# A gated cross-attention and FFN block: opening reordered, shorter VectorE chains, TensorE kept busy at the seams

### Which function is being tuned?

```python
xn = layernorm(x)
txt_proj, feat_proj = ctx @ Ws, xn @ W
h = tanh(txt_proj[:, None] + feat_proj[:, :, None] + b)      # [2, 2048, 77, 512]
rho = h @ w + (1 - q_mask) * -1e30
att = softmax(rho); txt_h = att @ ctx
w_s, b_s = tanh(txt_h @ Wcw + bcw), tanh(txt_h @ Wcb + bcb)
x = x + tanh(g_xattn) * (w_s * xn + b_s)
xq = int8_fake_quant(layernorm(x))        # one scale for the whole tensor
h = int8_fake_quant(silu(xq @ wq_gate.T) * (xq @ wq_up.T))   # one scale again
x = x + tanh(g_ffn) * (h @ wq_down.T)
```

### What was edited?

`x` pairs 0 and 1 are loaded first, then the first column blocks of W and Ws, now from SP instead of ScalarE's queue, then the other pairs; ScalarE issues the text's load when pair 0 is in. TensorE transposes the first four tiles before the text. The text's copies and first bias go from VectorE to ScalarE. 1/sqrt takes 8 operations instead of 11 and the mean and variance 6 instead of 7, so the chain has 14 instead of 18. `EARLY` is 9: tokens 6 to 8 are taken from `feat` on quarters 0 and 1, and on quarters 2 and 3 by sums of VectorE (`late_sums`) and one in-place tanh. VectorE copies tiles 12 to 15 to `xnT` and quarters 2 and 3 to `feat`; the projection of quarter 2 is interleaved with the last four transposes. The spread of Wcw and Wcb goes to piece 18, the crow projection that uses it from 8 to 30, the masks to piece 82.

At the seam to gate/up the division is split into 28 and 4 columns with the first part ahead of `soft_last`; the gate is multiplied into `tgr` early; residual and scale chains lose operations (5 to 4 before the 1/sqrt), `beta` is taken ahead of the scale, alpha and beta are scaled in one operation, and the scale of the weights (`sgux`) has a semaphore of its own. `keep_warm` is put at both seams: 100 and 28, 12 and 60. The variance itself, no longer kept by the chain, is formed at piece 520.

```diff
-    EARLY = 6
+    EARLY = 9
...
-        CROW_AT = 8
+        SPREAD_AT, CROW_AT, MASK_AT = 18, 30, 82
         STATS_AT = {84 + 4 * i: i for i in range(BT)}
-        CHAIN_AT = {148 + 2 * k: k for k in range(3)}
+        CHAIN_AT = {148 + 2 * k: k for k in range(2)}
...
-            for g in range(BT // 2):
+            x_pair(0)
+            x_pair(1)
+            sp.dma_start(w_sb[:, :, 0:P], W.rearrange("(k p) e -> p k e", p=P)[:, :, 0:P]).then_inc(w_in[0], 16)
+            sp.dma_start(ws_sb[:, :, 0:P], Ws.rearrange("(k p) e -> p k e", p=P)[:, :, 0:P]).then_inc(ws_in[0], 16)
+            for g in range(2, BT // 2):
...
+            act.wait_ge(x_in[0], 32)
             act.dma_start(txt, ctx_in.rearrange("b t d -> t b d")).then_inc(text_in, 16)
-            act.dma_start(w_sb[:, :, 0:P], W.rearrange("(k p) e -> p k e", p=P)[:, :, 0:P]).then_inc(w_in[0], 16)
-            act.dma_start(ws_sb[:, :, 0:P], Ws.rearrange("(k p) e -> p k e", p=P)[:, :, 0:P]).then_inc(ws_in[0], 16)
...
-            def early_tanh(part):
+            def early_tanh(part, t0, t1):
...
+            act.wait_ge(txt_transposed, 1)
+            for h in range(2):
+                last = nc.scalar.activation(txtT[:, 2 * h:2 * h + 2, :],
+                                            bank(h)[:, 0:2 * B * T].rearrange("p (k n) -> p k n", k=2), ACT.Identity)
+            last.then_inc(txt_copied, 1)
             copy_feat_first(0)
-            for part in range(1, Q4):
-                for i in range(4 * part, 4 * part + 4):
-                    copy_first(i)
-                early_tanh(part - 1)
-                copy_feat_first(part)
-            early_tanh(Q4 - 1)
+            act.wait_ge(txt_projected, 1)
+            nc.scalar.activation(atxt[:, 0, :], bank(AB[0])[:, 0:B * T], ACT.Identity, bias=bcol[:, 0:1])\
+              .then_inc(atxt_ready, 1)
+            for i in range(4, 8):
+                copy_first(i)
+            early_tanh(0, 0, 6)
+            copy_feat_first(1)
+            early_tanh(1, 0, 6)
+            for i in range(8, 12):
+                copy_first(i)
+            early_tanh(0, 6, EARLY)
+            early_tanh(1, 6, EARLY)
+            early_tanh(2, 0, 6)
+            early_tanh(3, 0, 6)
+            act.wait_ge(late_sums, 3)
+            rest = ring[:, 6 * S:9 * S].rearrange("p (t r) -> p t r", t=3)[:, :, 1024:S]
+            nc.scalar.activation(rest, rest, ACT.Tanh).then_inc(tanh_done, 1)
...
+                    if m == 0:
+                        act.wait_ge(sgux_ready, 1)
...
+            def rsqrt_ops(o, a, t, q):
+
+                return [lambda: v.tensor_scalar(o.bitcast(i32), a.bitcast(i32), -0.5, float(0x5f3759df),
+                                                ALU.mult, ALU.add),
+                        lambda: v.tensor_tensor(t, o, o, ALU.mult),
+                        lambda: v.tensor_tensor(t, t, a, ALU.mult),
+                        lambda: v.scalar_tensor_tensor(q, t, -10.0 / 3.0, t, ALU.add, ALU.mult),
+                        lambda: v.scalar_tensor_tensor(o, q, 5.0, o, ALU.add, ALU.mult),
+                        lambda: v.tensor_tensor(t, o, o, ALU.mult),
+                        lambda: v.scalar_tensor_tensor(t, t, -0.5 * 0.375 ** 3, a, ALU.mult, ALU.mult),
+                        lambda: v.scalar_tensor_tensor(o, t, 1.5 * 0.375, o, ALU.add, ALU.mult)]
 
             def mean_rstd_ops(s):
...
-                        lambda: v.tensor_tensor(c, st[:, :, 2], st[:, :, 5], ALU.add),
-                        lambda: v.scalar_tensor_tensor(vr, c, 1.0 / D, a, ALU.mult, ALU.add),
-                        lambda: v.tensor_scalar(c, vr, EPS, None, ALU.add)] + rsqrt_ops(rs, c, a)
-
-            STAT = 7 + 2 + 3 * 3
+                        lambda: v.scalar_tensor_tensor(c, st[:, :, 2], D * EPS, st[:, :, 5], ALU.add, ALU.add),
+                        lambda: v.scalar_tensor_tensor(c, c, 1.0 / D, a, ALU.mult, ALU.add)] + rsqrt_ops(rs, c, a, q)
+
+            STAT = 6 + 8
...
-            dve.wait_ge(txt_transposed, 1)
-            v.tensor_copy(txtT[:, 0:2, :], bank(0)[:, 0:2 * B * T].rearrange("p (k n) -> p k n", k=2))
-            v.tensor_copy(txtT[:, 2:4, :], bank(1)[:, 0:2 * B * T].rearrange("p (k n) -> p k n", k=2))\
-             .then_inc(txt_copied, 1)
             first_stats(2, 4, 1)
-            text_bias(0)
             first_stats(4, BT // 2, 2)
-            dve.wait_ge(cols_ready, 1)
-            v.tensor_copy(wcb_bc, cwcol.unsqueeze(3).to_broadcast([P, 2, EC, P])).then_inc(wc_spread, 1)
-            dve.wait_ge(mask_in, 16 * (Q4 * KG + JT))
...
+            for i in range(12, BT):
+                dve.wait_ge(xnT_ready, i)
+                dve.wait_ge(xn_transposed, i + 1)
+                v.tensor_copy(xnT[:, :, i * P:(i + 1) * P], bank(TB[i % 2]).rearrange("p (k c) -> p k c", k=EC))\
+                 .then_inc(xnT_ready, 1)
+            for part in (2, 3):
+                dve.wait_ge(feat_ready, part)
+                dve.wait_ge(projected, part + 1)
+                move(feat[:, 0, part * 512:(part + 1) * 512], bank(FB[part % 2])).then_inc(feat_ready, 1)
+            dve.wait_ge(feat_ready, Q4)
+            dve.wait_ge(atxt_ready, 1)
+            for t in range(6, EARLY):
+                v.tensor_scalar(ring[:, t * S + 1024:(t + 1) * S], feat[:, 0, 1024:S], atxt[:, 0, t:t + 1], None,
+                                ALU.add).then_inc(late_sums, 1)
...
+                if p == SPREAD_AT:
+                    dve.wait_ge(cols_ready, 1)
+                    v.tensor_copy(wcb_bc, cwcol.unsqueeze(3).to_broadcast([P, 2, EC, P])).then_inc(wc_spread, 1)
+                if p == MASK_AT:
+                    masks()
...
+            def weighted_mean(first, last):
+                link(v.reciprocal(den[:, first:last], den[:, first:last]))
+                return v.tensor_tensor(num[:, :, first:last], num[:, :, first:last],
+                                       den[:, first:last].unsqueeze(1).to_broadcast([P, 2, last - first]), ALU.mult)
+
+            dve.wait_ge(soft_step, 3 * Q4 * B)
+            link(weighted_mean(0, TILES - Q4))
             soft_last()
             dve.wait_ge(soft_step, 3 * Q4 * B + 3)
-            link(v.reciprocal(den[:, :], den[:, :]))
-            v.tensor_tensor(num[:, :, :], num[:, :, :], den[:, :].unsqueeze(1).to_broadcast([P, 2, TILES]), ALU.mult)\
-             .then_inc(soft_done, 1)
+            weighted_mean(TILES - Q4, TILES).then_inc(soft_done, 1)
...
-            link(v.tensor_tensor(ta[:, :], gate_ws[:, 0, :], rstd[:, :], ALU.mult))
-            link(v.tensor_scalar(resA[:, :], ta[:, :], tg[:, 0:1], 1.0, ALU.mult, ALU.add))
-
-            link(v.tensor_tensor(resB[:, :], resA[:, :], resA[:, :], ALU.mult))
-            link(v.tensor_tensor(resB[:, :], resB[:, :], var[:, :], ALU.mult))
+            link(v.tensor_tensor(ta[:, :], gate_ws[:, 0, :], tgr[:, :], ALU.mult))
+            link(v.scalar_tensor_tensor(resB[:, :], ta[:, :], 1.0, var[:, :], ALU.add, ALU.mult))
+            link(v.scalar_tensor_tensor(resB[:, :], ta[:, :], 1.0, resB[:, :], ALU.add, ALU.mult))
             link(v.tensor_scalar(resB[:, :], resB[:, :], EPS, None, ALU.add))
-            for op in rsqrt_ops(alpha[:, :], resB[:, :], tb[:, :]):
+            for op in rsqrt_ops(alpha, resB[:, :], tb[:, :], resA[:, :]):
                 link(op())
-            link(v.tensor_tensor(alpha[:, :], alpha[:, :], resA[:, :], ALU.mult))
-
-            link(v.tensor_tensor(tb[:, :], mstd[:, :], alpha[:, :], ALU.mult))
+            link(v.scalar_tensor_tensor(alpha, ta[:, :], 1.0, alpha, ALU.add, ALU.mult))
+            link(v.tensor_tensor(tb[:, :], mstd[:, :], alpha, ALU.mult))
...
+                if turn == 1:
+                    link(v.scalar_tensor_tensor(beta, mean[:, :], -1.0, alpha, ALU.mult, ALU.mult))
...
-            link(v.tensor_scalar(alpha[:, :], alpha[:, :], gmax[:, 3:4], None, ALU.mult))
-            link(v.scalar_tensor_tensor(beta[:, :], mean[:, :], -1.0, alpha[:, :], ALU.mult, ALU.mult))
-            v.tensor_scalar(sgux[:, :, :], sgu[:, :, :], gmax[:, 2:3], None, ALU.mult).then_inc(alpha_ready, 1)
+            v.tensor_scalar(ab[:, :, :], ab[:, :, :], gmax[:, 3:4], None, ALU.mult).then_inc(alpha_ready, 1)
+            v.tensor_scalar(sgux[:, :, :], sgu[:, :, :], gmax[:, 2:3], None, ALU.mult).then_inc(sgux_ready, 1)
...
+            pe.wait_ge(cols_ready, 1)
+            keep_warm(60)
+            for i in range(4):
+                transpose_rows(x_first(i), i)
             pe.wait_ge(text_in, 16)
             for k in range(EC):
                 for bt in range(B):
                     last = nc.tensor.transpose(bank(k // 2)[:, col:col + T], txt[:, bt, k * P:(k + 1) * P],
                                                ident[0:T, 0:T])
             last.then_inc(txt_transposed, 1)
-            pe.wait_ge(cols_ready, 1)
-            keep_warm(60)
-            for i in range(4):
-                transpose_rows(x_first(i), i)
+            pe.wait_ge(w_in[0], 16)
+            project(0)
```

(24 more changed lines are left out.)

61 lines of the change are left out of this document (34 added, 27 removed).

### What does the profiler show before the change?

How to read it: one execution, slowest core, us unless ns; L and a number is a source line. 1 busy time by engine, 2 the same in 40 slices (tenths; PEclk the granted TensorE clock), 3 DMA queues, 4 the chain that set the end, 5 groups by cost and what they waited for, 6 DMA issues and landing times.

```text
span 1385.9 us, 16773 instructions
## 1 busy us (share of the span) xinstructions
PE 1114.8 (80%) x6868; PEld 348.3 (25%) x6891; DVE 1167.7 (84%) x1679; ACT 1258.5 (91%) x481; POOL 13.9 (1%) x32
## 2 busy tenths in 40 slices
PE   6887678788677787689798798796666659999898
PEld 5321112112111221122122122121111125444343
DVE  7788989986999989778989888777999948888767
ACT  3999999999999999999999999999999956665695
POOL 4000000000000000000000000000000000000000
PEclk9999899999888999899999999999998879999999
DMA  6000011100110001000000100000000013412196
GB/s 222 1 16 1 31 52 56 48 13 16 39 39 23 23 16 36 1 1 1 1 22 22 44 0 1 0 0 0 1 1 0 1 31 130 155 51 62 57 320 238
DMA packets 29872, 61.43 MB, mean 44 GB/s; under 512 B 3771, under 2 KB 5835, under 8 KB 29797
## 3 DMA queue, kind: packets, MB, share of 16 engines
q1 hardware_dynamic: 27840, 59.52, 13.1%
q10 hardware_dynamic: 1253, 0.85, 0.2%
q0 software_dynamic: 704, 0.01, 0.0%
HBM read 46.20 MB, written 14.16 MB: 44 GB/s over the span
## 4 chain that ended last, share of the span: by engine, by line
ACT 72%; PE 19%; DVE 8%; issue 1%; DMA 0%; SPq 0%; DVEq 0%
ACT big L497 71%; PE ps L1164 11%; PE ps L1182 6%; DVE big L687 4%; DVE bn L622 1%; PE ps L981 1%; PE ps L1130 1%; PE ps L1144 0%; DMA wgu<-in_x_dram 0%; PE ps L1040 0%; DVE wgu L630 0%; ACT big L469 0%; ACT big L455 0%; DVE block_sums L730 0%; DVE aux L724 0%
## 5 line engine op out<-in xcount | busy, mean ns | idle before, releaser
L497 ACT ACTIVATE big<-big 128x6144 f32<-128x6144 f32 (+2 forms) x205 | 1062.8, 5322 | 5.0 <-DVE big L687 5.0
L687 DVE TENSOR_SCALAR big<-big,atxt 128x2048 f32<-128x2048 f32 (+2 forms) x918 | 798.6, 922 | 130.2 <-PE ps L1035 117.0
L1035 PE MATMUL ps<-big,wslide 128*32 128x512 f32 x4312 | 613.1, 625 | 190.4 <-ACT big L497 186.9
L1035 PEld LDWEIGHTS ps<-big,wslide 128*32 128x32 f32 x4312 | 131.4, 112 | 611.4 <-ACT big L497 322.6
L1164 PE MATMUL ps<-aux,wgu 128*128 128x512 bf16 x664 | 149.5, 379 | 0.8
L981 PE MATMUL ps<-big,aux 128*128 128x512 f32 x256 | 140.3, 638 | 2.1 <-ACT big L455 2.1
L1040 PE MATMUL ps<-big,wslide 128*32 128x512 f32 x616 | 87.9, 685 | 43.3 <-ACT big L497 43.3
L542 ACT ACTIVATE aux<-ps,sgux 128x512 f32<-128x512 f32 x88 | 59.9, 686 | 56.8 <-PE ps L1164 55.9
L925 DVE SCALAR_TENSOR_TENSOR big<-ps,sgux,aux 128x512 f32<-128x512 f32 x88 | 65.9, 749 | 25.8 <-PE ps L1164 17.3
L1164 PEld LDWEIGHTS ps<-aux,wgu 128*128 128x128 bf16 x680 | 65.3, 98 | 73.4
L1182 PE MATMUL ps<-wd,wgu 128*128 128x512 bf16 x345 | 77.9, 386 | 3.4 <-DVE wgu L941 3.0
(11 more groups left out here) (153 smaller groups left out, 419.5 us busy)
## 6 DMA issues: line engine op xcount, KB each, us to landing
aux<-in_x_dram SPq DMA_DIRECT2D x96, 256.0 KB, 2.7
out_dram<-aux SPq DMA_DIRECT2D x32, 256.0 KB, 3.8
hidden_spill<-big SPq DMA_DIRECT2D x6, 768.0 KB, 5.5
big<-hidden_spill SPq DMA_DIRECT2D x6, 768.0 KB, 8.0
wgu<-in_x_dram SPq DMA_DIRECT2D x11, 256.0 KB, 7.0
aux<-in_L_ffn_w_gate_dram SPq DMA_DIRECT2D x11, 256.0 KB, 2.6
aux<-in_L_ffn_w_up_dram SPq DMA_DIRECT2D x11, 256.0 KB, 2.9
aux<-in_L_ffn_w_down_dram SPq DMA_DIRECT2D x4, 704.0 KB, 4.2
```

The source lines that it names most:

```text
L497: nc.scalar.activation(unit, unit, ACT.Tanh).then_inc(tanh_done, 1)
L687: v.tensor_scalar(ring[:, place(p)], src, atxt[:, e, bt * T + t:bt * T + t + 1], None, ALU.add).then_inc(sums_ready, 1)
L1035: last = mm(bank(k)[32 * part:32 * part + 32, :], wslide[:, e, 31 - g:63 - g], unit[:, part * 512:(part + 1) * 512], start=(e == 0 and g = ...
```

### How fast was the old version?

| | us |
|---|---|
| median of 3 runs | 1391.44 (1388.95 to 1392.56) |
| profiled execution | 1387.73 |
| its span, first to last instruction | 1385.9 |
| TensorE busy | 1114.8 |
| VectorE busy | 1167.7 |
| ScalarE busy | 1258.5 |

### What happened to the run time?

Run time went down by 0.57%.

| | before | after |
|---|---|---|
| median, 14 executions each, us | 1389.49 (1386.92 to 1392.57) | 1381.36 (1378.40 to 1385.78) |
| profiled execution, us | 1387.73 | 1385.78 |
| its span, us | 1385.9 | 1384.0 |
| mean granted clock in it | 0.958 | 0.957 |

The ratio is 0.9943 [0.9928, 0.9958]: 8.1 us faster by the medians. The forecast of 1381.4 meets the median almost to the digit, and that is partly luck, since two errors cancel: it was made from 1391.44 with a gain of 10.0, and in the longer series before's median is 1389.49 and the gain 8.1.

What follows compares the result with a forecast made beforehand. ScalarE's tanh, 71% of the span, bounds the kernel during its stream; gate/up and down matmuls bound the stages behind. 5.1 + 1.5 + 1.9 + 1.45 = 10.0 us off the median 1391.44 gives 1381.4, range 1377.5 to 1386.5.

Steps and rivals of the forecast that it cites:

- the forecast's case: Whole kernel: all four gains arrive, 10.0 us in sum, 1378 to 1385, chance 0.65.
- rival 1: Opening: TensorE's clock falls between 29.6 and 33.9, costing 4.6; opening gives 0.5, time 1386.0; chance 0.14.
- three signs of being wrong: x pair 2 landing after 12.9, a ScalarE gap at unit 3 or 4, or clock 0.50 anywhere in the opening.
- Opening, 5.1: Stretch before the tanh stream: unit 3 starts at 51.6 instead of 56.70, 5.1 us gained, bounds 2.5 and 6.5.
- the wait before unit 3: Opening: nine early tokens fill the ring, so VectorE's sums wait for scoring; 0.3 us to spare, at worst about 1.3.
- the gap: Opening: ScalarE waits 3.4 us before quarter 2's tanh, the one gap left.
- Rival 1's evidence against: Opening: TensorE's granted clock was 1.00 throughout in before's profile, held against a clock fall there.
- The chain, 1.5: Seam to gate/up: fewer link steps 0.8, smaller division 0.2, three operations becoming one 0.45; sum 1.5 us.
- Warm first rows, 1.9: Seam to gate/up: warming holds the clock, saving 1.3 on narrow matmuls and some 0.6 on transposes; bounds 0 and 2.2.
- Down, 1.45: Seam to down: 2.2 won back from half clock less 0.75 waiting for 60 warming matmuls; bounds -0.7 and 2.2.
- the loss at half clock: Seam to down: 25 matmuls took 7.68 us where 49 take 10.74, so 2.2 us lost.
- Moves costed at nothing: Tanh stream: moved masks, spread, crow projection and text load cost nothing; without VectorE's slack, up to 2 us.

Runs made afterwards that it cites:

- open_filled: After plus 30 warming matmuls between the transposes of tiles 9 and 10 and 40 after project(3): 1377.75 us, ratio 0.9912.
- before_filled: Before plus 40 warming matmuls behind its last projection, where TensorE waits 2.76 us: 1391.56 us, ratio 1.000.
- open_filled_again: The same kernel as open_filled, run a second time together with later kernels: 1378.79 us, ratio 0.9912.
- filled_oldloads: open_filled with before's load order, text and slices of W and Ws on ScalarE's queue beside x from the start: 1379.61 us, ratio 0.992.
- last_filled: open_filled with 140, 42 (gate/up) and 52 (down) seam matmuls, plus 28 before each of the last four long units' scores, 6 before the last two short: 1379.41 us.

### Why was the prediction right, and where it was not?

- **Median and sign: right**, as a mixture, and the closeness is luck. The times and mean clocks suggest that the executions up to 1379.75 are the forecast's case and those from 1383.8 rival 1's (1386.0); only the longest has a trace that shows it. The median lies between the groups. I gave one time to the likeliest case, where after takes both; the chance of 0.14 for rival 1 was far too low if six of fourteen are in that group. Two of the three signs of being wrong that the prediction named came true in the profiled execution: the clock at 0.50 in the opening, and a ScalarE gap at unit 3 (2.49).
- **Opening, 5.1.** With the clock held 4.85 in open_filled, 4.1 to 5.3 in the five profiles with that opening: the step held. Inside it terms were mis-sized. The first transposes start at 11.29 to 12.12 in the profiles with the new loads rather than 11.6; the wait before unit 3, "cost nothing, at worst about 1.3", cost 1.02; the gap was 3.27 (3.4). Without the clock 0.17. Rival 1's 0.5 is close to that by luck: its loss of 4.6 was for project(2) alone, which cost 2.9, and the second hole, which it didn't name, cost another 1.5. Of the 4.85, the order of the loads is about 1.8 and the nine tokens about 1.5, each known to half a microsecond; the rest, about 1.5, is left for the shorter chain and the moved copies, which no run separated.
- **Rival 1's evidence against, 1.00 over the whole opening before**, was the step that failed: before's TensorE had other holes, and before_filled shows that even its clock can fall. Nor does a reading of 1.00 prove full speed: the earlier trace rows gives 1.00 for all of 0 to 51.46 us, and yet the 60 warming matmuls of the earlier trace rows took 0.098 us each, which the prediction itself called cold, against 0.0558 at the second seam of after. The place, 29.6 to 33.9, was right.
- **The chain, 1.5**: 1.72 and 1.73 (after, open_filled).
- **Warm first rows, 1.9**: 1.63 where the clock holds, -0.5 in the profiled execution. The idle left in front of the maximum was 2.62, not 2.0, since the 100 matmuls took 5.75 us instead of 6.3; that this idle time is the cause is not shown: the same 2.62 (2.61) stood in the seven profiles with 100 and 28, and the clock held in three of them (open_filled, open_filled_again, filled_oldloads) and fell in four. The groups of 140 and 42 closed it, and the clock held in all three kernels that had them, too few to tell the two apart.
- **Down, 1.45**: 2.22. Two terms were mis-sized. One is the pitch of the warming matmuls: 3.35 / 60 = 0.0558 us in after, not 0.0625. The Trainium skill's page "TensorE: Matmul & The Clock Gate", section "Wait — 56ns, not 53.3ns?", which gives 55.6 ns, was right. The row that I preferred was a block of 24 in 1.50 us; TensorE's row for the 60 has 3.51, so each of the further 36 took (3.51 - 1.50) / 36 = 0.0558, and the count of 24 was too short to divide by. The first real matmul starts 3.68 after the maximum against 3.35: 0.33 late instead of 0.75. The other term is the loss at half clock, taken as 2.2: from the first real matmul to the end of the span it is 1384.0 - 1304.07 = 79.93 against 1385.9 - 1303.42 = 82.48, so 2.55.
- **Missed altogether**: the last scores. In the last units of the stream the same group of 24 matmuls takes now 2.78 and now 4.2 to 4.5 us, in before too, and whether the last 40 take 4.67 or 6.20 differs between executions of one kernel (open_filled and open_filled_again). The group before it sorts the profiles: behind a slow group TensorE is idle for 0.7 to 0.9 us and the last 40 are fast (five profiles), behind a fast one it is idle for 2.4 us and they are slow (seven; before, fast after 2.43, is the one exception). A slow group fills its own hole, a fast one leaves it open. It cost after's profiled execution 1.54, nearly as much as the chain brought.
- **Moves costed at nothing** (masks, spread, crow projection, text): the stream shows next to nothing of them. It ends at 1120.63 against 1120.69 after an opening that gained 0.17, so 0.1 went, and ScalarE's waits for VectorE grew from 5.0 to 7.5 us, 2.49 of which is the one before unit 3.

Open: why the clock falls in one execution and not in another of the same kernel. The runs show where it falls and what it costs, and that filling both holes keeps it up in the opening (1.00 in all seven profiles so filled, a fall in all five with a hole left); they don't show what tips it.

### What carries over to other kernels?

Where TensorE feeds the engine that bounds a stage, a shorter path can open holes in TensorE's work, and part or all of the gain can then be lost to its clock: look for the holes in the new order, not in the old trace, and fill them with matmuls that end before the data come. Ask also which engine makes the hole: here ScalarE did, by taking six tanhs before a copy. Filler pays in a wait (here 3.9 us at the seams, 2.6 to 3.6 by the medians in the opening) and costs time on the path (last_filled). One profile is one execution: before trusting a clock of 1.00 in it, compare the mean granted clock of several.
